# Column sums two groups ahead, loads issued behind the first tile, strip ends over five groups, in a two-layer graph kernel

**Trace summary.** The page is one execution under the profiler, slowest core; times in us unless marked ns, Lnnn a source line. Parts: engine busy times, 40 slices in busy tenths (PEclk is TensorE's granted clock), DMA queues, the critical chain, the costliest instruction groups (busy, mean ns, idle before and its releaser), DMA issues.

```text
span 1238.7 us, 18156 instructions
## 1 busy us (share of the span) xinstructions
PE 1131.3 (91%) x7151; PEld 476.5 (38%) x7165; DVE 979.7 (79%) x556; ACT 907.8 (73%) x1178; POOL 32.6 (3%) x56
## 2 busy tenths in 40 slices
PE   3888889889889988999899889999999899999998
PEld 1333343334323433343344434444444344444443
DVE  6578788888977798879787888788877977778786
ACT  2667767777777777777787677777777777678864
POOL 3000010000000000000000000000000000000000
PEclk9989999999999999999999999999999999999999
DMA  8669888997899779967986787678776777449782
GB/s 339 224 249 357 315 309 325 347 340 272 330 352 332 268 282 361 340 228 302 351 294 238 282 315 289 240 261 324 257 258 256 283 287 268 180 160 393 269 290 84
DMA packets 44835, 354.67 MB, mean 286 GB/s; under 512 B 6672, under 2 KB 7696, under 8 KB 28368
## 3 DMA queue, kind: packets, MB, share of 16 engines
q10 hardware_dynamic: 28512, 298.86, 65.4%
q1 hardware_dynamic: 15040, 50.74, 10.9%
q0 software_dynamic: 1200, 3.93, 1.0%
HBM read 311.53 MB, written 40.89 MB: 285 GB/s over the span
## 4 chain that ended last, share of the span: by engine, by line
PE 61%; DMA 19%; DVE 7%; ACT 7%; issue 4%; SPq 1%; POOL 0%; ACTq 0%; DVEq 0%; POOLq 0%
PE l L494 22%; PE rank L472 11%; DMA mask<-before 9%; DMA adj<-adj_t 9%; PE part L510 7%; PE tot L457 5%; PE part L667 4%; PE rank L667 4%; ACT code L736 3%; DVE deg_acc L996 2%; PE part L472 2%; PE e L531 1%; PE e L556 1%; ACT before L700 1%; SPq L316 1%
## 5 line engine op out<-in xcount | busy, mean ns | idle before, releaser
L494 PE MATMUL l<-adj,h_all 128*64 128x512 f32 x2048 | 537.8, 605 | 0.1
L996 DVE TENSOR_TENSOR deg_acc<-deg_acc,adj 128x4096 f32<-128x4096 f32 x117 | 517.0, 4418 | 0.0
L982 DVE TENSOR_SCALAR mask<-adj 128x3072 bf16<-128x3072 f32 x128 | 225.1, 1758 | 158.9 <-DMA adj<-adj_t 101.9
L472 PE MATMUL rank<-mask,here 128*64 128x512 bf16 x1272 | 250.0, 391 | 56.2 <-DMA mask<-before 47.5
L731 ACT ACTIVATE w_direct<-rank 128x512 int16<-128x512 f32 x324 | 187.2, 598 | 41.8 <-PE rank L472 36.0
L736 ACT ACTIVATE code<-rank 128x1024 uint8<-128x1024 f32 (+1 forms) x180 | 162.6, 910 | 65.9 <-PE rank L472 65.4
L494 PEld LDWEIGHTS l<-adj,h_all 128*64 128x64 f32 x2048 | 148.1, 140 | 80.2 <-issue 12.9
L472 PEld LDWEIGHTS rank<-mask,here 128*64 128x64 bf16 x1272 | 72.7, 110 | 260.7 <-DMA mask<-before 68.6
L709 ACT ACTIVATE mask<-adj 128x1024 bf16<-128x1024 f32 x128 | 135.3, 1057 | 34.1 <-issue 28.4
L510 PE MATMUL part<-w_direct,support 128*64 128x512 bf16 x864 | 129.5, 379 | 0.0
L700 ACT ACTIVATE before<-tot,before_bias 128x512 bf16<-128x512 f32 x128 | 87.8, 686 | 56.0 <-PE tot L457 54.7
(11 more groups left out here) (159 smaller groups left out, 824.8 us busy)
## 6 DMA issues: line engine op xcount, KB each, us to landing
adj<-adj_t ACTq DMA_DIRECT2D x124, 2048.0 KB, 8.6
codes<-code ACTq DMA_DIRECT2D x74, 512.0 KB, 7.3
adj<-codes SPq DMA_DIRECT2D x40, 512.0 KB, 5.3
adj<-adj_t SPq DMA_DIRECT2D x4, 2048.0 KB, 17.6
mask<-codes SPq DMA_DIRECT2D x16, 512.0 KB, 5.4
code<-codes SPq DMA_DIRECT2D x9, 512.0 KB, 5.2
deg_acc<-codes SPq DMA_DIRECT2D x9, 512.0 KB, 5.3
mask<-before SPq DMA_DIRECT2D x256, 4.0 KB
```

Of the source, the lines that this page charges most:

```text
L472: ins = nc.tensor.matmul(bank[rows, chunks[c]], matrix[:, rows], mask[:, n % RING, k, chunks[c]], start=True, stop=True, skip_group_check= ...
L494: ins = nc.tensor.matmul(l0_ps[halves[c], :], h_all[:, place(tau), :], adj[:, n % SLOTS, cols], start=tau == 0, stop=True, skip_group_chec ...
L982: nc.vector.tensor_scalar(mask[:, n % RING, 0:OWN_TILE, :].rearrange("p k i -> p (k i)"), adj[:, n % SLOTS, 0:OWN_TILE * STRIP], 0.0, None ...
L996: nc.vector.tensor_tensor(deg_acc[:], deg_acc[:], adj[:, n % SLOTS, :], ALU.add).then_inc(deg_added, 1)
```

**Starting point.**

- median of 3 runs: 1238.83 us (1237.81 to 1239.29)
- the profiled execution: own time / span: 1240.43 us / 1238.7 us
- TensorE matmul busy: 1131.3 us (91%)
- VectorE busy: 979.7 us (79%)
- ScalarE busy: 907.8 us (73%)
- moved by DMA: 354.67 MB, mean 286 GB/s
- TensorE's mean granted clock: 0.985 of full

**Computes.**

```python
# layer 0
h = relu(layernorm(x))
deg = sum(adj, axis=1)
x = x + concat([h, adj @ h / (deg + 1)]) @ W.T
# layer 1
h = relu(layernorm(x))
support = h @ weight
mask = (adj != 0)
rank = cumsum(mask, axis=1); deg = rank[:, -1:]
k = minimum(deg, 100); pos = rank - (deg - k)
w = mask * where(pos > 0, 0.5 ** (k - pos), 0)
x = x + w @ support + bias
```

**Change tried.**

- `totals(n + 2)` stands in group n behind its third tile (its fourth for the first groups); before, `totals(n + 1)` stood ahead of group n's first tile. `fetch_before` and `put_before` of group n + 2 follow it.
- `load(n + 4)` is issued by ScalarE behind group n's first tile instead of behind its fourth.
- In a strip's last group both chunks of the first tile's rank come ahead of the first `l0` tile of the next group.
- The work at a strip's end is spread over groups 0 to 5 of the next strip instead of 0 to 3; on VectorE, `x1_sum` is cut in three (`x1_mix`, `x1_centre`, `x1_var`), and all of it stands behind the row sums.
- `first_supports` moves from SyncE's queue to GpSimd's.
- Some constants are filled by VectorE at the start instead of GpSimd.
- Strip 6 has 10 direct groups instead of 12; two more groups are stored as codes.

```diff
-DIRECT_GROUPS = (0, 2, 4, 6, 8, 10, 12, 12)
+DIRECT_GROUPS = (0, 2, 4, 6, 8, 10, 10, 12)
...
             put_before(0)
+            put_before(1)
             for n in range(total):
                 s, g = divmod(n, groups)
-                if n + 1 < total:
-                    put_before(n + 1)
-                if s and g == SUPPORTS_AT:
-                    first_supports(s - 1)
+                if n + 2 < total:
+                    put_before(n + 2)
...
                 pool.dma_start(adj_v[:], rows_t[s]).then_inc(adj_v_in, 16)
+                if s:
+                    first_supports(s - 1)
+            first_supports(strips - 1)
...
-            end_at = {(0, 0): [end_agg], (1, 3): [end_h1t], (2, 1): [end_support], (2, 3): [end_own]}
+            end_at = {(0, 0): [end_agg], (4, 0): [end_h1t], (4, 2): [end_support], (4, 3): [end_own]}
...
             pe.wait_ge(consts, 2)
+            totals(2)
             waiting = []
             for n in range(1, total):
                 s, g = divmod(n, groups)
-                totals_at = 2 if n < PE_SUMS else -1
-                if n + 1 < total and totals_at < 0:
-                    totals(n + 1)
+                totals_at = 3 if n < PE_SUMS else 2
                 for k in range(GROUP):
                     rank(n, k, 0)
+                    opens = g == groups - 1 and k == 0
+                    if opens:
+                        rank(n, k, 1)
                     if n + 1 < total:
                         l0(n + 1, k)
-                    rank(n, k, 1)
-                    if k == totals_at:
-                        totals(n + 1)
+                    if not opens:
+                        rank(n, k, 1)
+                    if k == totals_at and n + 2 < total:
+                        totals(n + 2)
...
-                fetch_at = (2, 1) if 1 <= n < PE_SUMS else (1, 1) if n == 0 else (0, -1)
+                fetch_at = (3, 1) if n < PE_SUMS else (2, 1)
                 if g == groups - 1:
                     neigh_copy(s)
-                if n + 1 < total and fetch_at == (0, -1):
-                    fetch_before(n + 1)
...
                     relu(n, k, 1)
+                    if k == 0 and n + SLOTS < total:
+                        load(n + SLOTS)
                     if k == 0 and n and not is_direct(n - 1):
                         store(n - 1)
-                    if (k, 1) == fetch_at:
-                        fetch_before(n + 1)
+                    if n == 0 and k == 1:
+                        fetch_before(1)
+                    if (k, 1) == fetch_at and n + 2 < total:
+                        fetch_before(n + 2)
...
-                if n + SLOTS < total:
-                    load(n + SLOTS)
...
                 masks(n + 2)
-                if s and g == 0:
-                    x1_sum(s - 1)
-                if s and g == 1:
-                    h1_part(s - 1)
                 if g == groups - 1:
                     first_rows(s)
                 row_sums(n + 1)
...
+                if s and g == 0:
+                    x1_mix(s - 1)
+                if s and g == 1:
+                    x1_centre(s - 1)
                 if s and g == 2:
+                    x1_var(s - 1)
+                if s and g == 3:
+                    h1_part(s - 1)
+                if s and g == 4:
                     residue(s - 1)
```

More of the change, by code:

```diff
@@ L49 @@
 PE_SUMS = 3
-SUPPORTS_AT = 10
 DVE_SHARE = 2560
@@ L198, in build_program @@
         consts = sem("consts")
+        fills = sem("fills")
         wmax_part = sem("wmax_part")
@@ L367, in _ @@
                         sp.wait_ge(dec_act, decoded(by_act, old))
-                if m == groups - 2:
-                    first_supports(strips - 1)
                 sp.dma_start(code_rooms[slot][0], codes[stored_before[s] + g]).then_inc(code_in[slot], 16)
@@ L386, in link, with first_supports @@
                 pool.wait_ge(pool_chain, steps[0])
+            def first_supports(e):
+                pool.wait_ge(lo_done, e + 1)
+                for half in range(2):
+                    row = own(e).start + half * (TILES // 2)
+                    rows = support[0:1, own(e), :].rearrange("p (t half) f -> p half t f", half=2)[:, half]
+                    for c in range(2):
+                        pool.dma_start(support_v[F * c + row:F * c + row + TILES // 2, c, :], rows).then_inc(support_v_in, 16)
             def diagonal(t, value, base):
@@ L396, in _ @@
                 link(nc.gpsimd.memset(matrix[0:1, :], -1.0))
+            for matrix, unit in ((here, 1.0), (here_z, -1.0 / ZERO_VALUE)):
                 link(nc.gpsimd.affine_select(out=matrix[:], in_=matrix[:], compare_op=ALU.is_gt, fill=0.0, base=0,
@@ L400, in _ @@
                 link(nc.gpsimd.memset(matrix[:, 0:1], 0.0))
[L401 to L417, removed]
+            pool.wait_ge(fills, 2)
+            for half, value, base in ((0, 0.0, -GROUP), (1, 1.0, -OWN_TILE)):
+                rows = steps_z[:, half, :].rearrange("p (c q) -> p c q", c=2)
+                compare = ALU.is_ge if half == 0 else ALU.not_equal
+                link(nc.gpsimd.affine_select(out=rows, in_=rows, compare_op=compare, fill=value, base=base,
+                                             pattern=[[-F, 2], [-GROUP, F // GROUP]], channel_multiplier=1))
             nc.gpsimd.nop().then_inc(consts, 1)
@@ L591, in end_own @@
                 ins.then_inc(own_ps, 1)
-            end_at = {(0, 0): [end_agg], (1, 3): [end_h1t], (2, 1): [end_support], (2, 3): [end_own]}
+            end_at = {(0, 0): [end_agg], (4, 0): [end_h1t], (4, 2): [end_support], (4, 3): [end_own]}
             early_at = {(12, 1): [end_ht], (13, 1): [end_linear], (15, 2): [end_degree]}
             pe.wait_ge(consts, 1)
+            pe.wait_ge(fills, 2)
             nc.tensor.matmul(e0_ps[:, 0:1], here[:], below[:], start=True, stop=True).then_inc(rank_bias_ps, 1)
@@ L796, in piece_std @@
                                      ACT.Abs_reciprocal_sqrt).then_inc(std_ready, 1)
-            end_at = {(0, 1): [partial_copy], (0, 2): [rank_v_copy], (1, 0): [x1_std], (2, 0): [h1t_copy],
-                      (2, 2): [support_hi], (3, 1): [support_lo, own_copy]}
+            end_at = {(0, 1): [partial_copy], (0, 2): [rank_v_copy], (3, 0): [x1_std], (4, 1): [h1t_copy],
+                      (4, 3): [support_hi], (5, 1): [support_lo, own_copy]}
             early_at = {(12, 3): [ht_copy]}
             squares_at = {(0, 3): 3, (2, 0): 4}
-            x_std_at = {(1, 3): 3, (2, 2): 4}
+            x_std_at = {(1, 2): 3, (2, 2): 4}
             piece_squares(0)
@@ L808, in _ @@
             find_zeros(0)
-            piece_squares(2)
             act.wait_ge(biases_ready, 2)
             fetch_before(0)
+            piece_squares(2)
             find_zeros(1)
@@ L951, in biases @@
                 dve.wait_ge(consts, 1)
+                dve.wait_ge(dve_step, steps[0])
                 nc.vector.tensor_reduce(before_bias[:], steps_z[:].rearrange("p a q -> p (a q)"), AX_X, ALU.add
@@ L1022, in degree, with x1_mix @@
                 nc.vector.reciprocal(st[:, 10, 0:TILES], st[:, 9, 0:TILES]).then_inc(r_ready, 1)
-            def x1_sum(e):
+            def x1_mix(e):
                 dve.wait_ge(lin_done, e + 1)
@@ L1035, in x1_sum, with x1_centre @@
                 step(nc.vector.tensor_tensor(t_a[:], t_b[:], x_all[:, own(e), :], ALU.add))
+            def x1_centre(e):
                 settled()
@@ L1039, in x1_sum, with x1_var @@
                 step(nc.vector.tensor_tensor(t_c[:], t_b[:], t_b[:], ALU.mult))
+            def x1_var(e):
                 settled()
@@ L1064, in decode @@
                                         ).then_inc(dec_dve, 1)
+            for matrix, unit in ((later, 1.0), (later_z, -1.0 / ZERO_VALUE)):
+                step(nc.vector.memset(matrix[:, tiles:], unit))
+                step(nc.vector.memset(matrix[:, 0:tiles], 0.0))
+                settled()
+                step(nc.vector.memset(matrix[0:1, tiles - 1:tiles], unit))
+            step(nc.vector.memset(ones[:], 1.0))
+            step(nc.vector.memset(below[:], 1.0))
+            step(nc.vector.memset(steps_z[:], 0.0))
+            settled()
+            step(nc.vector.memset(below[0:1, :], 0.0))
+            for half in range(2):
+                step(nc.vector.memset(steps_z[halves[half], 0, half * (F // 4):(half + 1) * (F // 4)], float(P)))
+            settled()
+            nc.vector.nop().then_inc(fills, 2)
             piece_centre(0)
@@ L1114, in _ @@
             e_last = strips - 1
-            end_late = {1: x1_sum, 5: h1_part, 9: residue}
+            end_late = {1: [x1_mix, x1_centre, x1_var], 5: [h1_part], 9: [residue]}
             def sums_out(s):
@@ L1135, in _ @@
                     decode(m)
-                if s == 0 and m in end_late:
-                    end_late[m](e_last)
+                if s == 0:
+                    for part in end_late.get(m, []):
+                        part(e_last)
                 nth = m - code_start[s]
```

**After the run.** The edit saved 3.9% of the run time.

The changed kernel takes 1190.66 us (median of 4; 1190.37 to 1191.9) against 1239.06 us before (median of 4): a ratio of 0.961, 95% interval 0.9594 to 0.9627, or 48.4 us less. The profiled execution spans 1188.6 us against 1238.7.

What follows compares the result with a forecast made beforehand. It took TensorE's idle time as the room, with transfers at 361 GB/s letting 275 us (125 to 400 us) shrink to 248. Terms 18 + 4 + 13 + 4 = 39 us; 1238.8 - 39 = 1200 us, range 1174 to 1229.

Steps and rivals of the forecast that it cites:

- the two waits: Main phase: TensorE idles 47.5 us for the small transfer of running counts, VectorE 101.9 us for adjacency loads.
- 18 + 4 + 13 = 35 us: TensorE idle time recovered: 18 us from 125 to 400 us, 4 between 60 and 125, 13 over 400 to 1050.
- one more tile and one more set of sums: Between a group's sums and their use: 16 more TensorE matmuls, estimated 2.3 us, more than the mean wait of 1.44 us.
- strongest way to be slower: TensorE meets the next-but-one group's load at its third tile, earlier loads crowd small transfers: 1271 us; slower 0.10.
- 0.5 us a group: In the slower case: 0.5 us more per group for half of the 128 groups, with nothing recovered.
- the size of the strip ends: Later strip ends free part of the 11.5 us TensorE waits for the normalised rows: 4 us.
- the 39 us: Whole kernel: total gain, 18 + 4 + 13 us of idle time plus 4 us from strip ends.
- The two more stored groups: Two more groups stored instead of used directly, counted as nothing.

**Why the prediction was right in the total, and wrong in two of its terms.**

The forecast was 1200 us (1174 to 1229), faster at 0.85; measured were 1190.66 us.

**The main cause is the earlier load, and two more moves that add to it.** With the load alone issued behind a group's first tile the kernel before took 1220.15 us, 23 us less; with the column sums a tile earlier as well 1210.45, 33 us less; most of the rest of the 48 us came from VectorE's strip-end work going behind the row sums: put back ahead of them, the changed kernel took 1204.07 us.

**Right: the two waits, and roughly what they were worth together.** The forecast took TensorE's 47.5 us for the transfer of the running counts and the idle time around late loads as the room, and counted 18 + 4 + 13 = 35 us of it as gained. The two moves together, without the strip ends, gained 33 us (ratio 0.9738, 0.969 to 0.9786), and the two waits fell to 0.9 us for the transfer and 1.7 us for loads. That the sizes agree so well is partly luck: the forecast counted idle time of TensorE alone, which fell by 22.5 us in the profiled execution with both moves (107.4 to 84.9); another 9.5 came from its busy time (1131.3 to 1121.8 us), which was in no term.

**Wrong: which of the two moves does it.** The forecast began with the sums: one more tile and one more set of sums, 2.3 us, more than the mean wait of 1.44 us. The transfer's wait did shrink as reckoned, from 47.5 to 9.1 us with the sums alone moved, yet the kernel got slower, 1264.12 us. The step that failed is that a wait removed is time gained: the sums wait for the mask of the next-but-one group, and so for its load. Ahead of a late load they put TensorE, ScalarE and the issue of the next load into one loop, which the chain showed at 17.0 us for two groups, 11 of them the load. The forecast named this meeting of TensorE with the load as the first half of its strongest way to be slower (1271 us); it is what happens, but only without the early load. That 1271 is near the 1264.12 measured is luck, since the 0.5 us a group behind it were an assumption. With the early load, the sums are worth 9.7 us.

**Wrong: the size of the strip ends.** The forecast gave them 4 us, as part of the 11.5 us that TensorE waited for the normalised rows. That wait is 6.0 us in the changed kernel, but the later strip ends are not what shortened it: with them put back it was not there at all. They are worth some 15 us all the same (ratio 0.9733 without them, 0.961 with them), by waits that the two other moves bring with them. The early sums need VectorE's mask of the next-but-one group, and in a strip's first group 5.4 us of mix, centring and variance stood ahead of the row sums and that mask; VectorE even idled 1.46 us in most strip ends before it could start them. So TensorE waited some 1.8 us for the mask in each strip end, 12.5 us in seven, with that work put back ahead of the row sums (1204.07 us); 1.8 us in seven with it uncut behind them (1192.68 us); and not at all in the changed kernel (1190.66 us). The waits and the times fall together.

The early load brings a second wait by the same road: it needs the row sums, and ScalarE, which issues it in its own list, stood still 2.60 us in one strip end, 19.1 us in seven, with its next codes behind it. With the load alone moved, this reached TensorE, as 15.6 us of waiting for codes in seven strip ends. With the sums moved too, TensorE's wait for the mask ended later than ScalarE's standing still in all seven strip ends, and TensorE's wait for codes was the same with and without the 19.1 us (20.9 and 20.8 us). What ScalarE's wait would cost by itself there, no run separates. Nor is it settled what the later groups of the small pieces add (the ratios 0.9733 and 0.9708 overlap in their intervals).

The Trainium skill, "PSUM — Partial Sum Buffer", section "Engine vs sequencer instructions", calls the queues of ScalarE, VectorE and GpSimd strict FIFO. The trace of the kernel with that work put back agrees: ScalarE's next code started at 670.30 us, behind the load's issue at 669.44 us, after 2.60 us of idling, though the ranks it reads were there at 667.94 us.

**By stage** the 39 us were spread otherwise than the gain measured: the first strip gained 13.7 us, where 4 were counted for 60 to 125 us and nothing before; the strips to 1075 us gained 16.4 and 22.4 us, where 18 and 13 were counted. The two more stored groups, counted as nothing, go with 2.4 us more in the tail. TensorE's granted clock (mean 0.985 of 2.4 GHz before, 0.995 after) was in no term; from 250 to 400 us it rose from 0.98 to 1.00 as its idle time fell from 15.1 to 6.4 us. TensorE's busy time fell from 1131.3 to 1120.2 us; the same 2048 matmuls of layer 0 took 529.7 us instead of 537.8. How much of that the clock brought was not tested by itself.

**What to carry to other kernels.**

Price a move by the loop that it closes, not by the wait that it removes: work that is pulled ahead of its use needs its own inputs as much earlier, and before those come early too it can cost more (22 us here) than it brings with them (9.7 us). When a sum or a DMA issue moves up in an engine's list, list everything it waits for and look at what the engine that produces it does first; ScalarE, which issues the load, stood still 2.60 us for it. Work at a strip end became worth some 15 us in this way, and putting the row sums ahead of the side work brought most of it back: they were ready, and filled the time in which VectorE had waited for TensorE. When several engines stand still at one place, look at the wait of the busiest one: here ScalarE's gap was the longer (2.60 us), and TensorE waited for something else.

**What the runs showed of the hardware.**

The 16 DMA engines moved 375 GB/s for 65 us, at a busy share of 0.98 (60 to 125 us of the changed kernel); before, 361 GB/s was the highest slice of the main phase and was taken as the ceiling, which was too low. The Trainium skill, "HBM Reference", section "Specifications (TRN2)", gives about 358 GB/s as a core's share and some 425 GB/s for a core that streams alone; this core ran alone, and the trace lies between the two. The median load took longer in the changed kernel (9.0 us from issue to landing, 8.6 before) and the stores of codes 11.0 us instead of 7.3; the kernel is faster all the same. That the transfers now share the engines more is a likely reason, and was not tested.
